# Graph network kernel: the last stage's weights prepared during the edge stage, other turns of node tiles, layer norm in three parts

**Profiler page.** One profiled execution on the slowest core, in us unless ns is written; L12 is line 12 of the kernel. 1 busy time (PEld: TensorE's weight loads), 2 busy tenths in 40 slices (PEclk: granted clock), 3 DMA queues, 4 the chain that ended last, 5 costly groups with the idle time before them and its releaser, 6 DMA issues. The chain is left out here.

```text
span 1507.9 us, 23444 instructions
## 1 busy us (share of the span) xinstructions
PE 1367.4 (91%) x7382; PEld 1143.9 (76%) x7382; DVE 1016.6 (67%) x1857; ACT 867.1 (58%) x763; POOL 489.5 (32%) x510
## 2 busy tenths in 40 slices
PE   3888887999999698799999999999999999998784
PEld 2777776777777576578888888888888888887562
DVE  7777776454434763677777777777777777764356
ACT  8200000333333211598888888888888888885561
POOL 1677776130000004533333333333333333300240
PEclk9999999999999799899999999999999999998797
DMA  5577776222222754333333333333333333200802
GB/s 145 169 206 205 207 220 181 73 78 71 77 78 63 263 170 136 100 94 94 87 87 88 88 93 95 94 94 87 87 87 88 89 90 93 79 23 6 209 0 68
DMA packets 71130, 164.41 MB, mean 109 GB/s; under 512 B 13454, under 2 KB 14006, under 8 KB 71078
## 3 DMA queue, kind: packets, MB, share of 16 engines
q0 software_dynamic: 26800, 87.84, 20.5%
q1 hardware_dynamic: 43336, 75.00, 17.4%
q10 hardware_dynamic: 942, 0.94, 0.3%
HBM read 145.75 MB, written 17.99 MB: 109 GB/s over the span
## 5 line engine op out<-in xcount | busy, mean ns | idle before, releaser
L1499 POOL DMA_INDIRECT X<-xa_rows,src_idx x167 | 160.8, 963 | 473.0 <-DVE U L1341 410.8
L1111 PE MATMUL pz<-w_hi,h_hi 128*128 128x512 f32 x668 | 270.9, 405 | 0.0
L1111 PE MATMUL pz<-w_hi,h_lo 128*128 128x512 f32 x668 | 261.9, 392 | 0.0
L1111 PE MATMUL pz<-w_lo,h_hi 128*128 128x512 f32 x668 | 261.1, 391 | 0.0
L453 ACT ACTIVATE wb_hi<-coef 128x512 fp32r<-128x512 f32 x64 | 40.5, 632 | 355.5 <-PEq L510 210.7
L334 PE MATMUL l_ps<-S,rows 128*128 128x128 f32 x1344 | 185.2, 286 | 32.6 <-DMA rows<-h_rows,src_idx 13.7
L334 PEld LDWEIGHTS l_ps<-S,rows 128*128 128x128 f32 x1344 | 163.9, 194 | 54.0 <-issue 41.1
L1341 DVE TENSOR_TENSOR U<-U,X 128x2048 f32<-128x2048 f32 (+1 forms) x83 | 189.1, 2278 | 5.2 <-ACT U L1241 5.0
L328 POOL DMA_INDIRECT rows<-h_rows,src_idx x168 | 163.1, 971 | 61.2 <-PE l_ps L334 30.7
L1118 PEld LDWEIGHTS pg<-one,U 128*128 128x128 f32 x1336 | 166.4, 191 | 11.0 <-issue 0.9
L1348 DVE TENSOR_TENSOR h_lo<-pt,h_hi 128x512 fp32r<-128x512 f32 x167 | 115.2, 690 | 78.6 <-ACT h_hi L1250 58.7
(11 more groups left out here) (193 smaller groups left out, 2342.1 us busy)
## 6 DMA issues: line engine op xcount, KB each, us to landing
coef<-in_bases SPq DMA_DIRECT2D x64, 256.0 KB, 2.7
ea<-in_edge_attr SPq DMA_DIRECT2D x84, 128.0 KB, 2.7
wx<-xb_parts SPq DMA_DIRECT2D x168, 64.0 KB, 1.8
h_rows<-h SPq DMA_DIRECT2D x10, 448.0 KB
xb_parts<-parts_b SPq DMA_DIRECT2D x10, 448.0 KB
w1ab<-in_w SPq DMA_DIRECT2D x4, 1024.0 KB, 8.1
rows<-h_rows,src_idx POOLq DMA_INDIRECT x168, 3.7
dst_b<-in_dst_e SPq DMA_DIRECT2D x42, 64.0 KB, 2.4
```

The lines of the kernel that those rows point to most:

```text
L1111: mm = eng.matmul(pz2[:, k % 2, :], part[:, k % 2, c * P:(c + 1) * P], w[:, c, :], start=(n == 0), stop=(n == 3 * KC - 1))
L1499: eng.indirect_dma_start(X[:, s, k * D:(k + 1) * D], None, xa_rows, bass.IndirectOffsetOnAxis(ap=src_idx[:, t:t + 1], axis=0))\
```

**Old kernel.**

- median of 3 runs: 1504.99 us (1503.3 to 1506.34)
- the profiled execution: 1509.67 us, span 1507.9 us
- busy share of the span: TensorE, its weight loads, VectorE, ScalarE, GpSimd: 91%, 76%, 67%, 58%, 32%
- stage `node_mlp`: first DMA issue to the end of the span: 1392.93 to 1507.9 us

**Task.**

```python
h = jnp.maximum(_layernorm(x, axis=-1), 0.0)
x = x + _L0_gnn_ref(h, L0_gnn_bases, L0_gnn_w_comp, L0_gnn_h_bias, edge_weight1, src, dst, edge_type_32)
h = jnp.maximum(_layernorm(x, axis=-1), 0.0)
x = x + _L1_gnn_ref(h, edge_index, edge_attr_64, L1_gnn_W1, ..., L1_gnn_gamma, L1_gnn_beta)

# _L1_gnn_ref, with its own x = h
edge_feat = jnp.concatenate([x[src], x[dst], edge_attr], axis=-1)
h = mish(edge_feat @ W1 + b1)
messages = mish(h @ W2 + b2)
agg = jax.ops.segment_sum(messages, dst, num_segments=x.shape[0])
u = mish(jnp.concatenate([x, agg], axis=-1) @ W3 + b3)
out = u @ W4 + b4
y = x + out
return (y - mu) * jax.lax.rsqrt(var + LN_EPS) * gamma + beta
```

**Change tried.** The split of W3's lower half and of W4 moves from `node_mlp` into `edge_mlp`: SyncE loads them there once the last edge products are through, and GpSimd makes both parts, in buffers that lie where the edge stage's X and U1 lay (W3 after the last hidden layer, W4 after the last transpose). The turns become (0), (1,2), (3,4), (5,6), (7,8), (9). The bias b4 is added to h1 by GpSimd, ahead of VectorE's sum. Variances come in three parts: tiles 0 to 4, 5 to 8, and 9; the normalisation is dealt out anew. The loads of b4, gamma and beta move from ScalarE's queue to SyncE's. In `node_products` the parts of W3's upper half change places with the late transposed tiles: only tiles 0 to 7 of x1 and 0 to 5 of h1 go to memory and back, the stores of x1 are issued behind the weight loads, and W3's upper half is split at the ninth tile, not at the tenth. At the end of `edge_mlp`, the first-half products of tiles 7 and 8 go together, ahead of the last sums.

```diff
 REAL = -(-E // P)
+X1_AWAY = 8
+H1_AWAY = 2 * (NT - Z3_LATE)
 HALF_PI = 1.5707963267948966
...
         with ExitStack() as kept:
-            ht_late = sbuf(kept, "ht_late", [P, NT, D], F32R)
+            w3a_hi = sbuf(kept, "w3a_hi", [P, KC, D], F32R)
+            w3a_lo = sbuf(kept, "w3a_lo", [P, KC, D], F32R)
         x1 = sbuf(whole, "x1", [NP, NT, D])
...
             with ExitStack() as kept:
-                w3a_hi = sbuf(kept, "w3a_hi", [P, KC, D], F32R)
-                w3a_lo = sbuf(kept, "w3a_lo", [P, KC, D], F32R)
+                ht_late = sbuf(kept, "ht_late", [P, NT, D], F32R)
             h1 = sbuf(st, "h1", [NP, NT, D])
...
                 with ExitStack() as st2:
-                    edge_mlp(nc, st2, sbuf, psum, sem, aggt, edge_weights, first_half, xa_rows,
+                    late_weights = edge_mlp(nc, st2, sbuf, psum, sem, aggt, edge_weights, first_half, xa_rows,
                              xb_parts, edge_attr, src_idx, dst_idx, dst_e, dst_row, dst_rel,
-                             win_node, iota, ident, wide)
+                             win_node, iota, ident, wide, w3, w4)
             with ExitStack() as st2:
-                node_mlp(nc, st2, sbuf, psum, sem, x1, x1_v, h1, h1_v, z3a, aggt, ident, w3, w4, b4, gamma, beta,
-                         out_v)
+                node_mlp(nc, st2, sbuf, psum, sem, x1, x1_v, h1, h1_v, z3a, aggt, ident, late_weights,
+                         b4, gamma, beta, out_v)
...
                     .then_inc(w3a_in, 16)
-            for t in range(0, NT, 2):
-                for own in NP_CUTS:
-                    eng.dma_start(x1_v[own, t:t + 2, :], x1[own, t:t + 2, :]).then_inc(x1_out, 16)
             eng.wait_ge(w1_lo_at, KC)
...
             eng.dma_start(w1ab[:, KC:CH, :], w2.rearrange("(c p) n -> p c n", p=P)).then_inc(edge_in, 16)
+            for t in range(0, X1_AWAY, 2):
+                for own in NP_CUTS:
+                    eng.dma_start(x1_v[own, t:t + 2, :], x1[own, t:t + 2, :]).then_inc(x1_out, 16)
             eng.wait_ge(pad_at, 2)
...
             for t in range(NT):
-                if t % 2 == 0:
+                if t % 2 == 0 and t < H1_AWAY:
                     eng.wait_ge(h_at, t + 2)
...
                 if t == Z3_LATE:
-                    eng.wait_ge(x1_out, 16 * NT)
+                    eng.wait_ge(h1_out, 16 * H1_AWAY)
                 eng.activation(ht(t, 0), view,
...
                     eng.activation(wc_hi[:, :], rawc[:, :], ACT.Copy).then_inc(edge_hi, 1)
-                if t == NT - 1:
+                if t == NT - 2:
                     eng.wait_ge(w3a_in, 48)
-                    eng.wait_ge(h1_out, 16 * NT)
+                    eng.wait_ge(x1_out, 16 * X1_AWAY)
+                    eng.wait_ge(h_at, NT)
                     eng.activation(w3a_hi[:, :, :], w1ab[:, 0:KC, :], ACT.Copy).then_inc(w3a_hi_at, 1)
...
 def edge_mlp(nc, st, sbuf, psum, sem, aggt, edge_weights, first_half, xa_rows, xb_parts, edge_attr,
-             src_idx, dst_idx, dst_e, dst_row, dst_rel, win_node, iota, ident, wide):
+             src_idx, dst_idx, dst_e, dst_row, dst_rel, win_node, iota, ident, wide, w3, w4):
...
     XB = sbuf(st, "XB", [P, 2, D])
+    with ExitStack() as late:
+        w3_hi = sbuf(late, "w3_hi", [P, KC, D], F32R)
+        w3_lo = sbuf(late, "w3_lo", [P, KC, D], F32R)
+        w4_hi = sbuf(late, "w4_hi", [P, KC, D], F32R)
+        w4_lo = sbuf(late, "w4_lo", [P, KC, D], F32R)
     X = sbuf(st, "X", [P, 2, GF])
...
     h_lo = sbuf(st, "h_lo", [P, 2, D], F32R)
+    with ExitStack() as late:
+        raw3 = sbuf(late, "raw3", [P, KC, D])
+        raw4 = sbuf(late, "raw4", [P, KC, D])
     ea = sbuf(st, "ea", [P, 2, TG * P])
...
     agg_zero = sem(st, "agg_zero")
+    raw_free = sem(st, "raw_free")
+    raw_in = sem(st, "raw_in")
+    w34_at = sem(st, "w34_at")
     pe_turns = sem(st, "l1_pe_turns")
...
             if j == GROUPS:
-                third_products(Z3_LATE, Z3_LATE + 1)
+                third_products(Z3_LATE, NT - 1)
             if there(j, -2):
...
             if j == GROUPS:
-                third_products(Z3_LATE + 1, NT)
+                third_products(NT - 1, NT)
...
                 times(U2, X2, i, d - 2, sin2, msg)
+            if j == GROUPS:
+                third_rows(Z3_LATE, NT - 1)
             if there(j, 2):
...
             steps(eng, step, 1, GROUPS)
-            third_rows(Z3_LATE, NT - 1)
             step(0, GROUPS + 1, GROUPS + 1)
...
+        def split(raw, hi, lo, done):
+            for c in range(KC):
+                eng.tensor_copy(hi[:, c, :], raw[:, c, :]).then_inc(w34_at, 1)
+                eng.wait_ge(w34_at, done + 2 * c + 1)
+                eng.tensor_tensor(lo[:, c, :], raw[:, c, :], hi[:, c, :].bitcast(F32), ALU.subtract)\
+                    .then_inc(w34_at, 1)
...
+        last = T if general else REAL
+        eng.wait_ge(z1_mm, last)
+        eng.sem_inc(raw_free, 1)
+        eng.wait_ge(raw_in, 32)
+        eng.wait_ge(hid, GROUPS)
+        split(raw3, w3_hi, w3_lo, 0)
+        eng.wait_ge(t_mm, last)
+        split(raw4, w4_hi, w4_lo, 2 * KC)
...
                     windows(i, d)
+            eng.wait_ge(raw_free, 1)
+            eng.dma_start(raw3[:, :, :], w3[D:2 * D, :].rearrange("(c p) n -> p c n", p=P))\
+                .then_inc(raw_in, 16)
+            eng.dma_start(raw4[:, :, :], w4.rearrange("(c p) n -> p c n", p=P)).then_inc(raw_in, 16)
...
-def node_mlp(nc, st, sbuf, psum, sem, x1, x1_v, h1, h1_v, z3a, aggt, ident, w3, w4, b4, gamma, beta, out_v):
...
-    turns = [(t, t + 1) for t in range(0, NT - 2, 2)] + [(NT - 2,), (NT - 1,)]
-    NORM_A = 6
-    raw = sbuf(st, "raw34", [P, 2 * KC, D])
-    w3_hi = sbuf(st, "w3_hi", [P, KC, D], F32R)
-    w3_lo = sbuf(st, "w3_lo", [P, KC, D], F32R)
-    w4_hi = sbuf(st, "w4_hi", [P, KC, D], F32R)
-    w4_lo = sbuf(st, "w4_lo", [P, KC, D], F32R)
+    return w3_hi, w3_lo, w4_hi, w4_lo
...
+def node_mlp(nc, st, sbuf, psum, sem, x1, x1_v, h1, h1_v, z3a, aggt, ident, late_weights,
+             b4, gamma, beta, out_v):
...
+    turns = [(0,)] + [(t, t + 1) for t in range(1, NT - 1, 2)] + [(NT - 1,)]
+    NORM_A, NORM_B = 5, NT - 1
+    w3_hi, w3_lo, w4_hi, w4_lo = late_weights
     in_hi = sbuf(st, "in_hi", [P, 2, KC, NP], F32R)
...
     p4 = psum(st, "p4", [P, 2, D])
-    w3_in = [sem(st, f"w3_in{c}") for c in range(KC)]
-    w4_in = sem(st, "w4_in")
-    w_hi_at = sem(st, "w34_hi_at")
-    w_lo_at = sem(st, "w34_lo_at")
     x1_back = sem(st, "x1_back")
...
         def _(eng):
-            w3_v = w3.rearrange("(c p) n -> p c n", p=P)
-            for c in range(KC):
-                eng.dma_start(raw[:, c, :], w3_v[:, KC + c, :])\
-                    .then_inc(w3_in[c], 16)
-            eng.dma_start(raw[:, KC:2 * KC, :], w4.rearrange("(c p) n -> p c n", p=P)).then_inc(w4_in, 16)
-            for t in range(0, NT, 2):
+            for n, v in enumerate((b4, gamma, beta)):
+                for own in NP_CUTS:
+                    eng.dma_start(rows[own, n, :], v.partition_broadcast(own.stop - own.start))\
+                        .then_inc(rows_in, 16)
+            for t in range(0, H1_AWAY, 2):
                 for own in NP_CUTS:
                     eng.dma_start(h1[own, t:t + 2, :], h1_v[own, t:t + 2, :]).then_inc(h1_back, 16)
-            for t in range(0, NT, 2):
+            for t in range(0, X1_AWAY, 2):
                 for own in NP_CUTS:
                     eng.dma_start(x1[own, t:t + 2, :], x1_v[own, t:t + 2, :]).then_inc(x1_back, 16)
-            eng.wait_ge(h1_back, 16 * NT)
-            eng.wait_ge(x1_back, 16 * NT)
+            eng.wait_ge(h1_back, 16 * H1_AWAY)
+            eng.wait_ge(x1_back, 16 * X1_AWAY)
             for t in range(NT):
...
                     for c in range(KC):
-                        if t == 0:
-                            eng.wait_ge(w_lo_at, c + 1)
                         for n, (h, w) in enumerate(((in_hi, w3_hi), (in_hi, w3_lo), (in_lo, w3_hi))):
...
                     first(g + 1)
-                if g == 0:
-                    eng.wait_ge(w_lo_at, KC + 1)
                 second(g)
...
         def _(eng):
-            for n, v in enumerate((b4, gamma, beta)):
-                for own in NP_CUTS:
-                    eng.dma_start(rows[own, n, :], v.partition_broadcast(own.stop - own.start))\
-                        .then_inc(rows_in, 16)
...
             input_high(0)
-            for c in range(KC):
-                eng.wait_ge(w3_in[c], 16)
-                eng.activation(w3_hi[:, c, :], raw[:, c, :], ACT.Identity)\
-                    .then_inc(w_hi_at, 1)
             input_high(1)
             input_high(2)
-            eng.wait_ge(w4_in, 16)
-            eng.activation(w4_hi[:, :, :], raw[:, KC:2 * KC, :], ACT.Identity).then_inc(w_hi_at, 1)
-            input_high(3)
             eng.wait_ge(eps_at, 2)
...
                         .then_inc(ut_at, 1)
-                if g == NORM_A // 2:
+                if g == 3:
```

(54 more changed lines are left out.)

**After the run.** Run time went down by 1.6%.

The changed kernel takes 1483.39 us, the median of 4 runs (1477.19 to 1484.25); the kernel before, on the same chip, 1505.66 us (1503.3 to 1509.28). The ratio is 0.9841, with a 95% interval of 0.9807 to 0.9875. The profiled execution took 1484.25 us, its span is 1482.5 us: 25.4 less than before.

The account below looks back on a forecast made before the run. A chain through all engines in the last stage, headed by the weights, sets the end. Gains of 12 + 8 + 3 + 4 + 1 = 28 us, less 3, make 25 us: 1480 us expected, 1468 to 1491.

Parts of the forecast that it names:

- The head: Start of the last stage: first product with W4 about 18 us after the edge stage's last sum, 13 us earlier.
- the lead: Last stage, after the first turns: the earlier start, with one tile through instead of two, counted in tiles as about 12 us.
- The turns: Last stage: a first turn of one tile takes some 7 us to W4, where two tiles took 9.9.
- The tail: Last stage, first turns to tile 9: bias on GpSimd and new variance parts give back about 8 us.
- the 3: 3 us taken off the sum for GpSimd's additions meeting VectorE's and for low clock in the gaps.
- The 8: Last stage's tail: about 8 us given back, against a pace of 13.3 us for two tiles.
- The end: After the last product: VectorE has three tiles to normalise instead of four, about 3 us less.
- The node stage: W3's upper half comes before TensorE asks for it, ending a wait of 4.2 us; counted as 4.
- The edge stage's end: Tiles 7 and 8 taken together end the edge stage perhaps 1 us earlier.
- The strongest way to the other side: Last stage: GpSimd's splits and additions hold up VectorE 1 us each, 26 us, giving about 1514 us; slower 0.03.

**Why the prediction was right.**

The prediction said 1480 us, 1468 to 1491, and faster; measured were 1483.39, a ratio of 0.9841 (0.9807 to 0.9875), 22.3 us less where 25 were forecast. The last stage carries most of it: 118.1 us before, 102.0 after, so 16.1 of the 25.4 us between the two profiled spans. That 25.4 lies so near the 25 is luck: the forecast parts come to 21.4 in the traces (11.0 and 2.7 and 2.4 in the last stage, 3.5 in the node stage, 1.8 at the edge stage's end), and the other 4 us lie in stretches that the prediction gave nothing for.

**The main cause** is that the last stage no longer loads and splits W3's lower half and W4. Before, VectorE's first sum stood behind the low parts and came 20.4 us after the edge stage's last sum, of which 16.2 went by until W4 had landed and 4.2 went into its split; now it comes 9.8 us after it. With the loads and the split alone put back in the last stage the kernel took 1490.86 us, 7.5 more than the changed one, and the first product with W4 came 27.3 us after the last sum, against 18.05. Between two traces in which GpSimd's additions delay VectorE alike, by about 1.2 us, the last stage with the loads and the split is 11.2 us longer than without (109.9 and 98.7). Loading early and splitting late was not tried, so how much of it the load alone would give is not shown.

**The head, point by point.** The prediction put the first product with W4 at about 18 us after the last sum, by adding the change of block, the input's two parts, twelve products at a low clock and a turn of one tile. It came after 18.05, and the parts fit too (2.9 for the change of block, 1.9, 5.0, 0.7 for the sum and 7.5 for the turn of one tile). The prediction then counted the lead in tiles, since one tile is through there instead of two, as 12 us. The second turn of before starts its W4 products 46.3 us after the last sum, with two tiles through; the third of after starts them at 41.9, with three. With 6.65 us for the tile, half of 13.3, the lead is 11.0.

**The turns.** That a first turn of one tile helps, was part of that sum. With the turns of before and the weights ready the last stage took 105.3 us, 3.3 more, and the kernel 1485.86 us, 2.5 more, which its interval doesn't tell from none. The turns are a small part.

**The tail was mis-sized.** The bias on GpSimd and the new parts of the variances were to give back 8 us between the first turns and tile 9, and 3 us came off for GpSimd's additions meeting VectorE's work and for a low clock, which leaves 5: it was 2.7. From the W4 products at 1436.06 to those of tile 9 at 1490.74 the kernel before needs 54.7 us; after, from 1422.41 to 1467.72, it is 45.3 us for one tile less, 52.0 with it. The term that was off in this trace is the 3.

VectorE's product of tiles 7 and 8 lasted 7.29 us for 1.23, up to the end of GpSimd's ten additions of beta. Without these additions it lasted 1.22 us, the last stage 96.4 us, and the tail gained 8.8 us by the same count (39.2 and 6.65 against 54.7), so the additions cost 6.1. In the trace where the product lasted 2.39 us, that of the kernel with W3's upper half split late, the tail gained 6.1 us (41.9 and 6.65 against 54.7), so there they cost 2.7, about the 3 that were forecast. Which of the two is the rule is not known: without the additions the median was 1480.55 us, 2.8 less, with intervals that overlap.

The 8 itself came out in part by luck. It stands on an even pace of 13.3 us for two tiles; without the additions the turn of tiles 7 and 8 still came 16.4 us after the one ahead, with the normalisation of three tiles on VectorE (4.4 us) in the chain before the low parts of these two, and tile 9 then followed after 9.6.

The prediction saw that GpSimd and VectorE would meet; where it named a larger cost, as the way to the other side, it spread it evenly, 1 us an addition. It did not ask where the ten additions, which stand together, would lie. In the kernel before they lay at 1457.97 to 1472.16 and the product that met them took 1.57 us for 0.69; in the new order (1436.71 to 1449.17) they lie where the turn of tiles 7 and 8 wants VectorE. TensorE stood idle for most of the wait: its granted clock was 1.00 from 1398.5 to 1436 and 0.76 from 1436 to 1458, and the 24 products behind, the first six of which took some 0.63 us each (the level of 1.2 GHz) and the last 0.40 (that of 2.4), took 7.28 us instead of 5.87. These 1.4 us are not the additions' doing: without them the same 24 products took 7.30.

The Trainium skill, page "SBUF — State Buffer", section "Summary: rules for kernel authors", says that where a VectorE instruction has two SBUF inputs while a GpSimd instruction reads SBUF, the second to issue waits until the first has finished. The traces agree that the product, whose two inputs lie in SBUF, is held; a sum with one input in PSUM kept its 0.67 us beside the additions. They differ in length: 2.39 us in one trace fits a wait for one addition, but 7.29 us is a wait for five of them, which run on without a gap.

**The end** was to be 3 us shorter with three tiles to normalise behind the last product: from tile 9's first W4 product to the end of the span it is 14.8 us against 17.2, so 2.4.

**The node stage** was to give 4.2 us, TensorE's wait for W3's upper half. The wait is gone, and that part is 3.5 us shorter. With the split of W3's upper half alone made late again the wait was 3.3 us, and the stretch from the first product there to the edge stage's end 3.5 us longer than in the changed kernel (3.5 to 7.0 against four traces with the early split); in the median 3.2 us, within the spread.

**The edge stage's end** is 1.8 us shorter in the trace, 17.0 to 15.1, against 1 predicted. Whether the new order gains it is not shown: five traces with that order showed 15.1 to 18.3 us. A further 2.4 us of the difference of the two traces lies ahead of the node stage, in a part whose instructions the change leaves alone. The five traces of the changed kernel and its variants begin the node stage at 504.8 to 506.3 us, the one of the kernel before at 508.65; why stays open.

**The strongest way to the other side**, 26 us lost to GpSimd's splits and additions, didn't come. The splits cost little where they went: two rows of four selection masks on VectorE took 2.25 and 2.01 us beside them instead of 0.64, but the stretch from the first product with W3's upper half to tile 7's, at the edge stage's end, took 796.1 us with them (793.5 to 797.6 in the four traces that have them) and 794.9 with the split back in the last stage, no more than the runs differ.

Not tried alone: the three parts of the variances and the bias on GpSimd. What the last stage gained beyond the weights (7.9 to 11.2 us) and the turns (3.3) of its 16.1, 2 to 5 us if the parts add up, is put down to them only by what is left.

**What to carry to other kernels.**

Preparation that needs only inputs belongs under the stage before, on an engine with room there: here two loads, and 16 instructions on GpSimd to split what they bring, cost the edge stage nothing that shows, and 7.5 us came back at the head of the next. When an order of work is shortened, look where work that used to lie harmlessly now falls, and not at its sum: ten additions in a row on GpSimd cost a product on VectorE 0.9 us before and, in the changed kernel's trace, 6 us after. A lead in a chain of turns is counted in work done, not in the start of the first product: 13.5 us earlier with one tile less through was 11 us.

**Not expected of the hardware.**

A VectorE product of two SBUF inputs, issued while GpSimd runs ten additions back to back, sometimes waits for one of them and sometimes for all that are left. Of four traces of kernels with the change's other parts and the additions, two show about 2.4 us for the product (2.37 and 2.39, where 1.22 is its time alone, the additions stretched to 13.9 us in all), and two show 7.29 us and, for a product of half the size (0.69 alone), 7.63 us (the additions unstretched, 12.46 and 12.47 us). The kernel before shows the short form: 1.57 us for 0.69, the additions stretched to 14.19. In three of the traces the product comes 6.25, 6.25 and 6.26 us after the first addition begins, and only the last of them shows the long form, so what decides is finer than these rows tell; it stays open.
